# A two-layer decoder: token choice pipelined; attention, experts and feed-forward reordered

## The edit

Selection: the scores, their ranking and the loads go by quarters (`x_loaded[t]`, `imp_copied, t + 1`); all token loads are issued at the start into four buffers; one-hot matrix and gather are 64 columns wide; batches are taken in pairs, and values of two batches come from one matmul. `Prepare` has three buffers for the parts that are stored, not two. In attention the order of the preparation is changed on every engine. In `experts` the store of a tile stands ahead of the load of down weights in the queue. In `feed_forward` GpSimd's addition waits for the product of the slice before, and the low part of the input is taken in four pieces.

```diff
 def sparse_select(nc, g, a):
         def _(sp):
             for t in range(NT):
+                sp.dma_start(g.xt[:, :, t * TT:(t + 1) * TT], a["xt"][:, :, t * TT:(t + 1) * TT]).then_inc(x_loaded[t], 16)
...
+            for r in range(PAIRS):
+                sp.dma_start(xtok[r][:, :, :], a["xtok"][:, 4 * r:4 * r + 4, :]).then_inc(tok_loaded[r], 16)
...
-            with sp.Fori(0, B // 2) as i:
-                for u in range(2):
-                    sp.wait_ge(gathered, 2 * i + u + 1)
-                    sp.dma_start(xtok[u][:, :, :], a["xtok"][:, bass.ds(4 * i + 2 * u, 2), :]).then_inc(tok_loaded[u], 16)
...
         def _(dve):
-            dve.wait_ge(imp_copied, NT)
...
+            for t in range(NT):
+                mine = slice(4 * t, 4 * t + 4)
+                dve.wait_ge(imp_copied, t + 1)
...
+                for n in range(4 * t, 4 * t + 4):
...
+            chosen = sel[:, :, 0:SLOTS]
...
         def _(pe):
             for t in range(NT):
+                pe.wait_ge(x_loaded[t], 16)
...
-            for b in range(B):
-                pe.wait_ge(row_used, C + b + 1)
-                for c in range(C):
-                    pe.matmul(row_ps[b % 2][:, :], xsel[:, c, b, :], wv[:, c, :], start=c == 0, stop=False)
...
+            for pair in range(PAIRS):
...
+                for head in range(2):
+                    for c in range(C):
+                        pe.matmul(ps[:, head, :, :],
+                                  xsel[:, c, pair, head:head + 2, :].rearrange("p k s -> p (k s)"),
+                                  wv[:, c, :].rearrange("p (n two d) -> p n two d", two=2, d=HD0)[:, :, head, :],
+                                  start=c == 0, stop=False)
...
 class Prepare:
-    RING = 4
+    RING, PARTS = 4, 3
...
 def sparse_attention(nc, g, a):
+        def mine(b):
+            return range(2 * b + (b > 0), 2 * b + 3)
...
         def _(sp):
+            for b in range(B):
+                for e in mine(b):
+                    prep.store_codes(sp, e)
+                for e in mine(b):
+                    prep.store_down(sp, e)
+                    prep.load(sp, e + prep.RING)
...
         def _(pool):
+            def batch(b, last, following):
+                pool.wait_ge(prep.d_ready, mine(b)[-1] + 1)
                 for e in mine(b):
                     prep.weigh(pool, e)
+                if following:
+                    values(b + 1)
+                for e in mine(b):
+                    prep.low(pool, e)
...
         def _(act):
                 if following:
                     queries(b + 1)
-                if last:
-                    for e in mine(b - 1):
-                        prep.high(act, e)
...
                 act.activation(at[:, :, :], head_ps[:, :, :], ACT.Copy).then_inc(av_copied, 1)
+                for e in mine(b):
+                    prep.high(act, e)
...
         def _(dve):
-                prep.decode(dve, mine(b)[0])
                 for q in range(2):
                     dve.wait_ge(exped, 2 * b + q + 1)
...
-                for e in mine(b)[1:]:
+                for e in mine(b):
                     prep.decode(dve, e)
...
 def experts(nc, g, a):
-                if N_SHARED <= j + 2 < N:
-                    e = expert(j + 2)
+                e = expert(j + 2) if N_SHARED <= j + 2 < N else None
+                if e is not None:
                     gate_up(j + 2, e)
-                    down(j + 2, e)
                 if 2 <= j < N_SHARED + 2:
                     store(j - 2)
+                if e is not None:
+                    down(j + 2, e)
...
 def feed_forward(nc, g, a):
         def _(pool):
                 pool.wait_ge(ev_dve, 4 * (N + 1))
+                if N >= 1:
+                    pool.wait_ge(h_done, N)
                 pool.tensor_tensor(x[:, 0, :, :], x[:, 0, :, :], x[:, 1, :, :], ALU.add).then_inc(summed, 1)
...
         def _(dve):
-                if n == 7 and t + 1 < NT:
-                    split_x(t + 1)
+                if n >= G_F - C and t + 1 < NT:
+                    c = n - G_F + C
+                    split_x(t + 1, slice(c, c + 1))
```

More of the change, by code:

```diff
@@ L268, in sparse_select @@
 def sparse_select(nc, g, a):
+    PAIRS = B // 2
     with ExitStack() as ctx:
@@ L292, in sparse_select @@
         sel = sb("sel", [P, 2 * B, P])
-        xtok = [sb(f"xtok{i}", [P, 2, D]) for i in range(2)]
-        xsel = sb("xsel", [P, C, B, P])
-        valid = sb("valid", [P, B, P])
+        xtok = [sb(f"xtok{r}", [P, 4, D]) for r in range(PAIRS)]
+        xsel = sb("xsel", [P, C, PAIRS, 4, SLOTS])
+        valid = sb("valid", [P, PAIRS, 4, SLOTS])
         imp_ps = ctx.enter_context(nc.psum_tensor("s_imp_ps", [P, T], F32))
         row_ps = [ctx.enter_context(nc.psum_tensor(f"s_row{i}", [P, 512], F32)) for i in range(2)]
-        xsel_ps = [ctx.enter_context(nc.psum_tensor(f"s_xs{i}", [P, 512], F32)) for i in range(2)]
-        loaded, weights, wib_ready = sem("loaded"), sem("weights"), sem("wib_ready")
+        xsel_ps = [ctx.enter_context(nc.psum_tensor(f"s_xs{i}", [P, C, 2 * SLOTS], F32)) for i in range(2)]
+        gate_loaded, tables, weights, wib_ready = sem("gate_loaded"), sem("tables"), sem("weights"), sem("wib_ready")
+        x_loaded = [sem(f"x_loaded{t}") for t in range(NT)]
+        tok_loaded = [sem(f"tok_loaded{r}") for r in range(PAIRS)]
         imp_done, imp_copied, dve_step, sel_ready = sem("imp_done"), sem("imp_copied"), sem("dve_step"), sem("sel_ready")
-        zeroed = sem("zeroed")
-        tok_loaded = [sem(f"tok_loaded{i}") for i in range(2)]
-        gathered, xsel_copied = sem("gathered"), sem("xsel_copied")
+        zeroed, gathered, xsel_copied = sem("zeroed"), sem("gathered"), sem("xsel_copied")
         row_done, row_used = sem("row_done"), sem("row_used")
@@ L310, in _ @@
         def _(sp):
[L311 to L314, removed]
+            sp.dma_start(wi[:, :], a["wi0"]).then_inc(gate_loaded, 16)
+            sp.dma_start(bi[:, :], a["bi0"].to_broadcast([P, 1])).then_inc(gate_loaded, 16)
             for t in range(NT):
-                sp.dma_start(g.xt[:, :, t * TT:(t + 1) * TT], a["xt"][:, :, t * TT:(t + 1) * TT]).then_inc(loaded, 16)
-            for dst, src in ((wk[:, :, :], a["wk0"]), (wv[:, :, :], a["wv0"]), (bk[:, :], a["bk0"]), (bv[:, :], a["bv0"])):
+                sp.dma_start(g.xt[:, :, t * TT:(t + 1) * TT], a["xt"][:, :, t * TT:(t + 1) * TT]).then_inc(x_loaded[t], 16)
+                if t == 0:
+                    sp.dma_start(g.consts[:, :], a["consts"]).then_inc(tables, 16)
+                    sp.dma_start(g.shift[:, :], a["shift"]).then_inc(tables, 16)
+            for r in range(PAIRS):
+                sp.dma_start(xtok[r][:, :, :], a["xtok"][:, 4 * r:4 * r + 4, :]).then_inc(tok_loaded[r], 16)
+            for dst, src in ((wk[:, :, :], a["wk0"]), (bk[:, :], a["bk0"]), (wv[:, :, :], a["wv0"]), (bv[:, :], a["bv0"])):
                 sp.dma_start(dst, src).then_inc(weights, 16)
@@ L336, in _ @@
                                ACT.Identity, bias=bi[:, :]).then_inc(imp_copied, 1)
[L337 to L342, removed]
+            for r in range(PAIRS):
+                act.wait_ge(gathered, r + 1)
+                act.activation(xsel[:, :, r, 0:2, :].rearrange("p c k s -> p c (k s)"), xsel_ps[r % 2][:, :, :], ACT.Copy)
+                act.activation(xsel[:, :, r, 2:4, :].rearrange("p c k s -> p c (k s)"), xsel_ps[r % 2][:, :, :], ACT.Copy)\
+                   .then_inc(xsel_copied, 1)
         @block.vector
@@ L355, in _ @@
-            step(dve.tensor_reduce(own[:, :], sel[:, :, :], AX.X, ALU.add))
+            dve.wait_ge(tables, 32)
+            dve.tensor_copy(g.shift[:, 0:1], g.const("nib_shift"))
+            step(dve.tensor_scalar(later[:, :], g.const("tri"), -1.0, 1.0, ALU.mult, ALU.add))
             n_ge, ties, after, keep = (small[:, k, :] for k in range(4))
             ones = g.const("ones")[:, 0:1].to_broadcast([P, S])
[L358 to L366, removed]
+            for t in range(NT):
+                mine = slice(4 * t, 4 * t + 4)
+                dve.wait_ge(imp_copied, t + 1)
+                step(dve.tensor_tensor(sel[:, mine, :], imp[:, 2 * t:2 * t + 2, :].rearrange("p b (q i) -> p (b q) i", q=2),
+                                       bc(g.const("ident"), 1, [P, 4, P]), ALU.mult))
+                step(dve.tensor_reduce(own[:, mine], sel[:, mine, :], AX.X, ALU.add))
+                for n in range(4 * t, 4 * t + 4):
+                    b, q, bar = n // 2, n % 2, own[:, n:n + 1]
+                    earlier = g.const("tri")[:, q * S:(q + 1) * S]
+                    dve.scalar_tensor_tensor(unread[:, 3 * (n % 4), :], imp[:, b, :], bar, ones, ALU.is_ge, ALU.mult,
+                                             accum_out=n_ge[:, n:n + 1])
+                    dve.scalar_tensor_tensor(unread[:, 3 * (n % 4) + 1, :], imp[:, b, :], bar, earlier, ALU.is_ge, ALU.mult,
+                                             accum_out=ties[:, n:n + 1])
```

(123 more changed lines are left out.)

17 lines of the change are left out of this document (5 added, 12 removed).

## The program it belongs to

```python
# layer 0, attention: 16 heads of 32
importance = (x @ Wi + bi)[..., 0]
threshold = sorted_desc[:, int(S * 0.2)]
sparse_mask = maximum(importance > threshold, one_hot(top_k(importance, 32)))
q = x @ Wq + bq
k = (x @ Wk + bk) * mask
v = (x @ Wv + bv) * mask
out = softmax(q k^T / sqrt(32)) v @ Wo + bo
...
# layer 0, mixture: 16 experts, 4 per token, and one shared; weights fp4 * scale
w = FP4_LUT[packed >> shifts & 15] * repeat(scales, 128)
y = (silu(x @ w_gate) * (x @ w_up)) @ w_down
...
# layer 1, feed-forward: 512 -> 2 * 1408 -> 512, weights fp4 * scale
y = (silu(x @ w_gate) * (x @ w_up)) @ w_down
```

## Baseline

| what | value |
| --- | --- |
| median of 3 runs | 2489.37 us (2486.86 to 2494.13) |
| profiled execution | 2480.99 us, span 2479.2 us |
| busy: TensorE, VectorE, ScalarE, GpSimd | 77%, 71%, 48%, 35% |
| selection | from 0 to 148.4 us |
| its ranking on VectorE, L361 to L365 | 42.68 to 62.19 us |
| values of one batch to the next, L396 | 4.68 us (142.62, 147.31) |
| attention | 148.5 to 439.7 us |
| ends of the second decoding, first and last batch | 181.5 and 404.0 us |
| GpSimd at 326.48 and 340.09 us | two subtractions L511, 8.01 us; a multiply L498, 2.94 us |
| experts, window 684 to 1216 us | TensorE 504.48 us busy, granted clock 0.99 |
| longest TensorE wait in 740 to 830 us (L1379) | 4.6 us |
| feed-forward, window 2180 to 2408 us | TensorE 218.55, VectorE 208.93 us busy, clock 1.00 |
| two GpSimd additions L2497 in a row | 2301.02 and 2307.67 us |
| TensorE in it | a group matmul every 0.215 us (2301.09, 2301.30); two down blocks 2302.41 to 2303.77 us |

### One profiled run, no edit

The page is one execution under the profiler, slowest core; times in us unless marked ns, Lnnn a source line. Parts: engine busy times, 40 slices in busy tenths (PEclk is TensorE's granted clock), DMA queues, the critical chain, the costliest instruction groups (busy, mean ns, idle before and its releaser), DMA issues. The chain is left out here.

```text
span 2479.2 us, 33578 instructions
## 1 busy us (share of the span) xinstructions
PE 1917.2 (77%) x12096; PEld 1241.4 (50%) x12204; DVE 1767.4 (71%) x2601; ACT 1202.2 (48%) x2131; POOL 863.0 (35%) x518
## 2 busy tenths in 40 slices
PE   2788774307299999998677999988984767799996
PEld 1447653304276677775464767664541324344444
DVE  4339995795877888887574465663545998999976
ACT  0013322554377888887522233233445865466654
POOL 1014444220235888886451222241001002343330
PEclk8988886658699999999898999998996987999998
DMA  4223645201246999999730000021335320000002
GB/s 153 68 102 109 225 165 191 87 0 19 93 164 209 250 260 259 263 245 288 206 147 1 1 1 1 1 119 52 102 102 203 138 76 1 0 1 1 1 1 68
DMA packets 118421, 271.00 MB, mean 109 GB/s; under 512 B 29105, under 2 KB 53169, under 8 KB 114546
## 3 DMA queue, kind: packets, MB, share of 16 engines
q1 hardware_dynamic: 100562, 226.15, 26.3%
q0 software_dynamic: 17696, 42.72, 8.5%
HBM read 191.76 MB, written 78.15 MB: 109 GB/s over the span
## 5 line engine op out<-in xcount | busy, mean ns | idle before, releaser
L1493 DVE SCALAR_TENSOR_TENSOR x_part<-x_group,x_scale,x_part 128x256 f32<-128x256 f32 (+1 forms) x660 | 263.8, 441 | 105.6 <-ACT x_part L1435 96.7
L1379 PE MATMUL x_group<-x_xt,x_gu 128*128 128x256 f16 (+1 forms) x2640 | 314.5, 261 | 26.5 <-ACT x_part L1435 14.3
L1435 ACT ACTIVATE x_part<-x_group,x_scale 128x256 f32<-128x256 f32 (+1 forms) x660 | 255.1, 445 | 56.5 <-PE x_group L1379 56.2
L1379 PEld LDWEIGHTS x_group<-x_xt,x_gu 128*128 128x128 fp8e4 x2640 | 232.8, 99 | 75.0 <-ACT x_part L1435 15.5
L1344 POOL TENSOR_TENSOR x_part<-x_part 128x512 f32<-128x512 f32 (+1 forms) x165 | 204.8, 1249 | 139.6 <-DVE x_part L1493 138.7
L2497 POOL TENSOR_TENSOR f_part<-f_part 128x1024 f32<-128x1024 f32 x44 | 120.4, 2737 | 187.0 <-DVE f_part L2524 187.0
L170 PE MATMUL mean_n<-residual,const_tables 128*128 128x256 f32 x320 | 78.8, 400 | 135.3 <-PEq L767 99.2
L1832 POOL TENSOR_TENSOR c_pt<-c_pt,const_tables 128x1024 f32<-128x1024 f32 x32 | 75.9, 2371 | 260.1 <-ACT c_pt L1806 260.1
L2395 PE MATMUL f_group<-f_x_hi,f_raw 128*128 128x512 f16 x352 | 138.4, 393 | 33.1 <-DVE f_part L2524 25.6
L2261 ACT ACTIVATE z_pt<-z_s 128x1024 f32<-128x1024 f32 x128 | 119.7, 1054 | 51.1 <-PE z_s L2232 50.0
L2524 DVE SCALAR_TENSOR_TENSOR f_part<-f_group,f_scale,f_part 128x512 f32<-128x512 f32 x176 | 123.9, 742 | 26.0 <-ACT f_part L2446 20.6
(11 more groups left out here) (337 smaller groups left out, 4874.9 us busy)
## 6 DMA issues: line engine op xcount, KB each, us to landing
x_d_hi<-down_hi SPq DMA_DIRECT2D x50, 768.0 KB
x_gu<-codes_gu SPq DMA_DIRECT2D x50, 384.0 KB, 4.9
x_d_lo<-down_lo SPq DMA_DIRECT2D x50, 384.0 KB
p_w<-d_s SPq DMA_DIRECT2D x17, 768.0 KB, 7.0
down_hi<-p_hi SPq DMA_DIRECT2D x17, 768.0 KB, 4.5
aux<-ct SPq DMA_DIRECT2D x2, 4096.0 KB, 13.4
cross_values<-y_v_out SPq DMA_DIRECT2D x16, 512.0 KB, 3.1
z_v_st<-cross_values SPq DMA_DIRECT2D x8, 1024.0 KB, 7.7
```

The costliest lines, as they stand in the source:

```text
L1379: mm = pe.matmul(group_ps[s % 2][:, q, columns(j)], codes[:, q, col:col + P], xt[u][:, k, q, columns(j)], start=k == 0, stop=k == 1)
L1435: act.activation(part[n % PARTS][:, q, o % 2, columns(j)], group_ps[s % 2][:, q, columns(j)], ACT.Copy, scale=scale[v][:, o, q:q + 1]).the ...
L1493: dve.scalar_tensor_tensor(x, group_ps[s % 2][:, 2 + q, columns(j)], scale[v][:, o, 2 + q:3 + q], x, ALU.mult, ALU.add).then_inc(ev_dve, 1)
```

## Measured

Run time went down by 5.9%.

The changed kernel takes 2342.98 us (median of 4 runs, 2341.3 to 2347.29) against 2491.02 us of the kernel before (median of 4, 2486.86 to 2494.13). The ratio is 0.9409, interval 0.9389 to 0.943. The profiled execution of before (2480.99 us) lay about 10 us under its median, so the two traces differ by 136.6 us and not by 148.

| stage (us) | before | after | difference | forecast |
| --- | --- | --- | --- | --- |
| selection, up to the first queries | 148.5 | 103.3 | -45.2 | -51 |
| attention, up to the first normalization | 291.3 | 240.7 | -50.6 | -50 |
| from there to the feed-forward, experts included | 1644.4 | 1641.1 | -3.3 | -3 |
| feed-forward, up to the last normalization | 361.0 | 323.6 | -37.4 | -33 |
| rest | 34.0 | 33.9 | -0.1 | 0 |

The account below looks back on a forecast made before the run. It took a serial chain to bound selection, VectorE attention and TensorE the feed-forward. Selection minus 51, attention minus 50, feed-forward minus 33 and experts minus 3 summed to minus 137: 2352 us, range 2318 to 2385.

Parts of the forecast that it names:

- attention: Attention stage: VectorE sets the pace; batches minus 37, first batch plus 4, tail minus 17, in all minus 50 us.
- the selection: Selection stage, a serial chain: ranking quarters as they land and pairing values ends it near 97 us, not 148: minus 51.
- the feed-forward: Feed-forward stage: product at 0.68 us instead of 2.73, TensorE's 6.2 us bounding an iteration that took 6.6: minus 33 us.
- the batches: Attention: decoding both experts last removes most stretching; 26.5 us a batch instead of 31.8, minus 37 us over seven.
- the first batch: Attention: a third expert in the first batch adds 4 us.
- the tail: End of attention, about 36 us before the change: minus 17 us.
- cheaper input split and decoding: Feed-forward: the cheaper input split and the decoding quarter, counted with the shorter iteration in the minus 33 us.
- Masks: Selection: ranking from about 16 to 40 us and mask passes on half the columns start the gather near 44, not 67.7.
- Row sums and gather: Selection: without waits for token fetches, row sums and gather take about 20 us.
- The values in pairs: Selection: values formed in four pairs of batches take about 17 us instead of 37.5.
- The wait of TensorE of 4.6 us: Experts: the store ahead of loads removes one TensorE stall of about 4.6 us: minus 3 us.
- The other side: Attention batches 12 us longer from ScalarE's splits, PSUM accumulations stretched, only selection's 51 gained: about 2530 us; slower 0.01.

## Looking back

### Why the prediction was right

**The main cause.** Three stages carry the outcome, none of them alone: attention is 50.6 us shorter, the selection 45.2 and the feed-forward 37.4. In two of them the cause is the same: a VectorE pass of certain kinds that meets GpSimd's work runs until that work is done, and the change puts GpSimd's work beside passes that do not suffer. In the feed-forward a run shows it: with the one wait of GpSimd's addition taken out again the stage went from 323.6 to 373.9 us. In attention VectorE's stretched time, by which passes run longer than undisturbed, falls from 66.0 to 31.0 us; a tail shorter by 18.3 us is apart from that. In the selection the gain is a chain whose parts start earlier, read from the traces; no run undid it.

The total, forecast as 137 us, was 148 by the medians and 136.6 between the traces. That the second agrees to under 1 us is luck: the selection gave 6 us less than forecast, the feed-forward 4 more, and inside attention the batches gave 33 us instead of 37, the first batch cost 0.7 instead of 4, and the tail gave 18.3 instead of 17.

**Feed-forward: right in kind, a little small.** The forecast was 33 us, because the product of 2.73 us would fall to 0.68, the accumulations from PSUM would keep their 0.74, and TensorE's 6.2 us would then bound an iteration, with a cheaper input split and decoding for the rest. Measured were 0.685 us, 0.746 and 6.22; TensorE is busy for 200.3 of 204 us from 2070 to 2274 at a granted clock of 1.00. The 0.43 us an iteration make about 14 us in the three later token tiles. The larger part, 21.2 us, came from the first tile, where VectorE also decodes the weights and two of its integer passes fell from 26.8 us to 6.3. With the addition's wait taken out again, and nothing else, the product went back to 2.28 us on average and those two passes to 26.8 us, so the wait is the cause; what the input split in pieces adds was not tried by itself. The Trainium skill (SBUF — State Buffer, section "Who interferes with whom") says that GpSimd and VectorE share a pair of SBUF ports, and that VectorE contends with GpSimd when it has two SBUF inputs beside a GpSimd instruction that reads SBUF, or works in a two-port mode, but not with one SBUF input otherwise. This case's traces agree on the product and the accumulation: the product with two SBUF inputs took 2.86 us beside a GpSimd addition of 2.75, and the accumulation, with one input from PSUM and one from SBUF, kept 0.75 beside an addition. The integer passes have one tensor input in SBUF and stretched too (0.41 to 2.52 us); no run here shows their mode.

**Attention: the total right, the reason half right.** Forecast were 26.5 us a batch, a tail shorter by 17 and a first batch longer by 4, together 50 us. Measured: 27.1 us, 18.3 and 0.7; the sum is 50.6. That the decoding would escape stretching came true (65.0 us in 17 decodings, 111.9 before). Part of it moved to the normalization (28.1 to 36.8 us), as forecast, and to the pass on the maxima (9.1 to 15.2), which was not. The step that was missing is that both decodings in a row also fill the time in which TensorE and ScalarE bring the next scores: with one of them put back mid-batch, attention took 259.2 us, and 16.6 us more of that went into waits and only 2.7 into stretching. No single order carries the stage. Put back alone, GpSimd's order cost 4.3 us, ScalarE's rounding in the middle of the next batch 10.9, one of the two decodings mid-batch 18.5, and two buffers for the stored parts instead of three 6.9. The first batch took only 0.7 us more with its third decoding of 3.9 us, since its first queries ran in 7.14 us instead of 8.83 and a stretched pass of 1.75 us was gone. In the tail the last expert's decoding, which stood behind the last output at 418.94 us, now ends ahead of it, at 326.51 us with the last output from 335.68. The rows on VectorE, first before, then after:

```profile
417.36 1.66 DVE L707 SCALAR_TENSOR_TENSOR residual<-a_spare,a_bo,residual 128x256 f32<-128x256 f32 x4 [13.37 <-PE a_spare L630]
418.94 0.61 DVE L484 TENSOR_SCALAR p_gu<-p_gu,fp_shifts 128x768 int32<-128x768 int32 x1
```

```profile
325.89 0.62 DVE L510 SCALAR_TENSOR_TENSOR p_d<-p_d,fp_shifts,p_tmp 128x384 int32<-128x384 int32 x1
...
335.68 1.66 DVE L721 SCALAR_TENSOR_TENSOR residual<-a_spare,a_bo,residual 128x256 f32<-128x256 f32 x4 [9.17 <-PE a_spare L647]
```

The third buffer is not the reason: with two, the tail kept its 17.5 us.

**Selection: 6 us too much.** It was to end near 97 us and ended at 103.3; the forecast's own terms add up to 95. Masks were due at 44 us and were used at 46.94: the broadcast of the gate weights took 7.57 us beside GpSimd's zero fills. With these put behind it the broadcast took 0.43 us and the masks were used at 43.65; in five altered kernels that leave them ahead it took 4.04 to 4.08 us and the masks were used at 42.64 to 44.10, so most of these 3 us belong to the one profiled execution. Row sums and gather took 19.0 us for a forecast of 20, keys 14.8 for 14.1. The values in pairs are the mis-sized term: 22.6 us (80.7 to 103.3) for a forecast of 17, against 37.5 before, since one pair follows the other after 5.10 us where one batch took 4.68. There was luck here too. In two of five altered kernels with the same selection the gather ran at a granted clock of 0.50 instead of 1.00, and the stage ended at 114.3 and 114.8 us; in the other three it ended at 99.3 to 100.7.

**Experts: not shown either way.** The stage around them is 3.3 us shorter in these two traces for a forecast of 3. But with the experts unchanged this stage took 1641.1 to 1643.9 us in seven traces of the changed kernel and its altered forms, against 1644.4 in the one of the kernel before, so the gain may be as little as 0.5 us. The wait of TensorE of 4.6 us that was to go is indeed gone from the same part of the stage, and where VectorE waited up to 7.7 us for ScalarE at the end of the shared tiles, the longest such wait is now 1.5. The order of store and loads was not tried by itself.

**The other side.** That roundings ahead of the exponentials would lengthen each batch by 12 us did not come: VectorE waited for exponentials 10.8 us in all, six times, the longest 4.2.

### What to carry to other kernels

Where GpSimd works beside VectorE, list VectorE's passes by what they read, and start GpSimd's instruction from the semaphore of the last pass that it would hold up, so that it runs beside reads of PSUM and reductions: one such wait was worth 50 us in the changed kernel here. Moving work to hide one wait can uncover another, so add up stretched time and idle time of the bounding engine, not one of them. A long pass that depends on nobody is best put where the engine would wait for another's chain.

### What the runs showed of the hardware that was not expected

A zero fill, which reads nothing, held a VectorE copy from SBUF to SBUF like GpSimd's arithmetic does: the copy of 0.43 us took 7.57 and ended at 11.39 us, where the second of two fills had ended at 11.11. In five altered kernels with the same start the copy got in between the two fills and took 4.04 to 4.08 us. Why it came behind both in the one execution is not shown.

TensorE's granted clock in the gather differed between kernels whose selection is the same. The windows from 52 to 66 us, with length, busy time and count of TensorE matmuls, weight loads, VectorE, ScalarE and GpSimd, then the granted clock, first the changed kernel and then the one without the addition's wait:

```profile
52.00:66.00 14.00, 12.82 (x116) 12.69 (x115) 0.00 (x0) 4.34 (x8) 0.00 (x0) 1.00 0.00 1
```

```profile
52.00:66.00 14.00, 14.00 (x68) 14.00 (x67) 0.00 (x0) 2.17 (x4) 0.00 (x0) 0.50 0.01 1
```

In both TensorE had been idle for 19.2 us before the row sums, the matmuls ahead of the gather, which began at 46.94 us in the one and 42.64 in the other. In the first the clock rose from 1.2 to 2.4 GHz within the row sums and the gather's start, in the second it stayed at 1.2 GHz to the end of the gather although TensorE was busy throughout, and rose in the first matmuls of the keys (granted 0.56 from 74 to 80 us, 1.00 from 80 to 100); a pair of batches took 3.58 against 6.83 us, and the selection ended at 103.3 against 114.3 us. Three more kernels with the same selection show the first course, one more the second, and so does the one with the zero fills put late. One kernel may well take both: of the four runs without the addition's wait three took 2407.2 to 2407.85 us and one 2395.72, the latter at a mean granted clock of 0.903 against 0.895 to 0.897, but only one was traced. What decides between the courses stays open.
